# Residual sums by TensorE in PSUM, a norm as a diagonal product, and a last block in fp32

## The edit

The residual (`plus`) is brought into PSUM by a product with the identity, and the network's result is turned onto it by products with the identity that accumulate, so that the next norm reads its statistics from PSUM. In both mixtures the last block is not split: its rows multiply the fp32 weights directly, with tokens as output rows, into the same banks. Norm 3's reciprocal root is spread to a diagonal matrix by ScalarE, and a product with it adds the normed tiles to `x` in PSUM; norm 4 reads them there, and VectorE copies the sum to SBUF later. The routers' logits are computed with tokens as rows.

```diff
-    def tensor_logits(self, pe, ident):
-        (gh, gl), out = self.gates, self.core.bank67[0:18, 0, :]
-        pe.matmul(out, gh, self.X.Xh[:, :], start=True, stop=False)
-        pe.matmul(out, gl, self.X.Xh[:, :], start=False, stop=False)
-        pe.matmul(out, gh, self.X.Xl[:, :], start=False, stop=True).then_inc(self.lt_done, 1)
-        pe.wait_ge(self.lt_ready, 1)
+    def tensor_logits(self, pe):
+        (gh, gl), X = self.gates, self.X
         for t in range(T):
-            op = pe.transpose(self.core.bank67[:, 1, 18 * t:18 * t + 18], self.LT[:, P * t:P * t + P], ident[0:18, 0:18])
+            if t % 2 == 0:
+                pe.wait_ge(X.ready, X.count(t // 2))
+            at = slice(P * t, P * t + P)
+            for tokens, gates in ((X.Xh, gh), (X.Xh, gl), (X.Xl, gh)):
+                first = t == 0 and gates is gh and tokens is X.Xh
+                op = pe.matmul(self.core.bank67[:, 0, 18 * t:18 * t + 18], tokens[:, at], gates, start=first,
+                               stop=tokens is X.Xl, skip_group_check=True)
         op.then_inc(self.logits_done, 1)
...
     def scalar(self, act):
         E, EX = self.E, self.EX
-        act.wait_ge(self.lt_done, 1)
-        act.activation(self.LT[:, :], self.core.bank67[0:18, 0, :], ACT.Copy).then_inc(self.lt_ready, 1)
...
+        def natural(t):
+            pe.wait_ge(self.h_ready, f0 + self.F)
+            return pe.matmul(self.natural_tile(t), b["h"][:, (self.F - 1) % 2, P * t:P * t + P],
+                             self.blocks[-1]["d"], start=self.plus is None and t % 2 == 0, stop=False,
+                             skip_group_check=True)
+
+        def begin_sum():
+            self.plus_ready(pe)
+            for h in range(2):
+                pe.matmul(self.natural_bank(h)[:, 0:HALF], ident[:, :], self.plus[:, 2 * h:2 * h + 2, :], start=True,
+                          stop=False, skip_group_check=True)
+
+        def turn_onto(h):
+            pe.wait_ge(self.y_ready, 2 * self.n + h + 1)
+            for t in (2 * h, 2 * h + 1):
+                op = pe.matmul(self.natural_tile(t), b["y"][:, P * t:P * t + P], ident[:, :], start=False, stop=True,
+                               skip_group_check=True)
+            op.then_inc(self.turned, 1)
...
         pe.wait_ge(self.sg_ready, f0 + self.F - 1)
-        for f, fillers in zip((self.F - 2, self.F - 1), self.fillers):
-            c.keep_busy(pe, c.bank01[:, self.F % 2, :], fillers)
-            down(f)
-        if self.apart:
-            pe.wait_ge(self.apart_scaled, T)
+        pe.wait_ge(self.hm_ready, f0 + self.F - 1)
+        if not self.natural:
+            begin_sum()
+            down(self.F - 2)
+            down(self.F - 1)
+            while_copied()
+            for h in range(2):
+                turn_onto(h)
+            return
+        if self.plus is None:
+            c.keep_busy(pe, self.natural_bank(0), 2)
+        else:
+            begin_sum()
+        down(self.halved - 1)
+        self.natural_ready(pe)
         for h in range(2):
-            pe.wait_ge(self.y_ready, 2 * self.n + h + 1)
-            for i in range(2):
-                at = HALF * h + P * i
-                op = pe.transpose(c.bank67[:, h, P * i:P * i + P], b["y"][:, at:at + P], ident[:, :])
-            op.then_inc(self.turned, 1)
+            for t in (2 * h, 2 * h + 1):
+                natural(t)
+            turn_onto(h)
...
             def _(pe):
                 pe.wait_ge(sem("busy_set"), 1)
-                core.keep_busy(pe, core.bank67[:, 1, :], 12)
+                core.keep_busy(pe, core.bank67[:, 1, :], 14)
...
-                ffns[0].tensor(pe, lambda eng: eng.wait_ge(lo_done, n_la), ident)
-
+                def seed_mid(h):
+                    pe.matmul(core.bank01[:, h, 0:HALF], ident[:, :], x[:, 2 * h:2 * h + 2, :], start=True, stop=False,
+                              skip_group_check=True)
+                pe.wait_ge(biased, 2)
+                ffns[0].tensor(pe, lambda eng: eng.wait_ge(lo_done, n_la), ident, lambda: seed_mid(0))
+                seed_mid(1)
                 loaded(pe, "mask")
                 for k in range(NCK):
                     kv[1].tensor_keys(pe, k)
-                for k in range(NCK):
-                    kv[1].tensor_values(pe, k)
-                pe.wait_ge(ffn_added, 2)
-                core.keep_busy(pe, core.bank67[:, 0, :], 17)
+
+                for t in range(T):
+                    pe.wait_ge(norms[3].normed, 3 * T + t + 1)
+                    pe.wait_ge(rstd_spread, t + 1)
+                    pe.matmul(mid[t], spread_rstd[:, t, :], x1[:, t, :], start=False, stop=True, skip_group_check=True)\
+                      .then_inc(mid_done, 1)
+                kv[1].tensor_values(pe, 0)
+                core.keep_busy(pe, core.bank45[:, 1, :], 5)
 
                 norms[4].tensor(pe, ident, lambda eng: None)
-                core.keep_busy(pe, core.bank01[:, 0, :], 4)
-                for h in range(2):
-                    pe.wait_ge(halves[1].ready, halves[1].count(h))
-                routers[0].tensor_logits(pe, ident)
+                kv[1].tensor_values(pe, 1)
+                routers[0].tensor_logits(pe)
 
                 def first_mixture(eng):
                     eng.wait_ge(selected, 4)
                     eng.wait_ge(lo_done, n_moe0)
                     eng.wait_ge(kv[1].v_stored, 2 * NCK)
+                    eng.wait_ge(mid_kept, 2)
                     eng.wait_ge(kv[1].k_ready, 2 * NCK)
...
-                for k in range(NCK):
-                    kv[1].scalar_keys(act, k)
+                kv[1].scalar_keys(act, 0)
+                for t in range(T):
+                    act.wait_ge(norms[3].rstd_ready, 3 * T + 2 * (t // 2) + 2)
+                    act.activation(spread_rstd[:, t, :], ident[:, :], ACT.Copy, scale=norms[3].buf["rstd"][:, t:t + 1])\
+                       .then_inc(rstd_spread, 1)
+                kv[1].scalar_keys(act, 1)
...
                 ffns[0].vector(dve)
-                dve.wait_ge(x1_affine, 1)
-                norms[3].vector_statistics(dve, ffn_sum(0, x1, x1))
-
+                norms[3].vector_statistics(dve, ffn_sum(0))
                 for t in range(T):
                     dve.wait_ge(norms[3].aggr_done, 3 * T + t + 1)
-                    dve.scalar_tensor_tensor(out=x1[:, t, :], in0=x1[:, t, :], scalar=norms[3].buf["meanvar"][:, t, 0:1],
-                                             in1=g2_all, op0=ALU.subtract, op1=ALU.mult).then_inc(ln2_scaled, 1)
-                dve.wait_ge(biased, 2)
-                for t in range(T):
-                    dve.wait_ge(ln2_scaled, t + 1)
-                    dve.wait_ge(norms[3].rstd_ready, 3 * T + 2 * (t // 2) + 2)
-                    dve.scalar_tensor_tensor(out=x[:, t, :], in0=x1[:, t, :], scalar=norms[3].buf["rstd"][:, t:t + 1],
-                                             in1=x[:, t, :], op0=ALU.mult, op1=ALU.add)\
-                       .then_inc(norms[3].normed, 1)
-                norms[4].vector_statistics(dve, lambda t: dve.wait_ge(norms[3].normed, 3 * T + t + 1))
+                    dve.scalar_tensor_tensor(out=x1[:, t, :], in0=norms[3].src(t), scalar=norms[3].buf["meanvar"][:, t, 0:1],
+                                             in1=g2_all, op0=ALU.subtract, op1=ALU.mult).then_inc(norms[3].normed, 1)
+                norms[4].vector_statistics(dve, lambda t: dve.wait_ge(mid_done, t // 2 * 2 + 2))
                 norms[4].vector_apply(dve)
                 halves_vector(dve, halves[1], norms[4])
+                for h in range(2):
+                    dve.tensor_copy(x[:, 2 * h:2 * h + 2, :], core.bank01[:, h, 0:HALF]).then_inc(mid_kept, 1)
                 for k in range(NCK):
                     kv[1].vector_values(dve, k)
                 routers[0].vector(dve)
                 ffns[1].vector(dve)
-                dve.wait_ge(ffns[1].apart_added, 1)
-                norms[5].vector_statistics(dve, ffn_sum(1, x, x))
+
+                def keep(h):
+                    dve.tensor_copy(x[:, 2 * h:2 * h + 2, :], ffns[1].natural_half(h)).then_inc(ffn_added, 1)
+                norms[5].vector_statistics(dve, ffn_sum(1))
+                keep(0)
                 norms[5].vector_apply(dve)
+                keep(1)
...
-                for t in range(T):
-                    ffn_sum(2, x, x)(t)
+                last_sum(0)
+                last_sum(1)
```

More of the change, by code:

```diff
@@ L159, in __init__ @@
         self.h = core.sb("ffn_h", [P, 2, N])
-        self.logitsT = self.h[0:18, 0, :]
         self.la = [a[:, N * i:N * i + N] for i in range(4)]
@@ L194, in vector_statistics @@
             wait_source(t)
-            dve.bn_stats(stats[:, t, :], self.src[:, t, :]).then_inc(self.stats_done, 1)
+            dve.bn_stats(stats[:, t, :], self.src(t)).then_inc(self.stats_done, 1)
             if t >= 1:
@@ L818, in __init__ @@
             core.comb = sb("comb", [P, T, P])
-        self.C, self.LT = core.comb, core.shared.logitsT
+        self.C = core.comb
```

(122 more changed lines are left out.)

4 lines of the change are left out of this document (2 added, 2 removed).

## The computation

```python
def _L0_attn_ref(x, ...):                      # linear attention, with two norms inside
    ...
    x = layer_norm(x + attn, g1, b1)
    ffn = (silu(x @ Wg + bg) * (x @ Wu + bu)) @ Wd + bd
    return layer_norm(x + ffn, g2, b2)

def _L0_ffn_ref(x, ...):                       # 16 experts of 64, top 2, and a gated shared one of 352
    out = einsum('nef,efd,ne->nd', silu(g) * h, w_down, combine) + shared * sigmoid(x @ shared_gate_w.T)

def _L1_ffn_ref(x, ...):                       # 8 experts of 256, top 2, and a shared one of 256
    out = (shared + routed) / 3

x = x + _L0_xattn_ref(_layernorm(x), ...)
x = x + _L0_attn_ref(_layernorm(x), ...)
x = x + _L0_ffn_ref(_layernorm(x), ...)
x = x + _L1_xattn_ref(_layernorm(x), ...)
x = x + _L1_attn_ref(_layernorm(x))
x = x + _L1_ffn_ref(_layernorm(x), ...)
```

## The kernel as it stood

| | before |
|---|---|
| time, median of 3 runs | 220.44 us (219.59 to 220.86) |
| profiled execution: time | 219.33 us |
| profiled execution: span of the slowest core | 217.5 us (cores: 215.2 to 217.5) |
| TensorE busy, fillers included | 197.6 us (91%) |
| VectorE / ScalarE / GpSimd busy | 148.1 / 118.1 / 80.1 us |
| fillers (L135) | 140, 37.8 us |
| mean granted TensorE clock, slowest core | 0.989 |

### Profiler output for the unedited kernel

One profiled execution on the slowest core, in us unless ns is written; L12 is line 12 of the kernel. 1 busy time (PEld: TensorE's weight loads), 2 busy tenths in 40 slices (PEclk: granted clock), 3 DMA queues, 4 the chain that ended last, 5 costly groups with the idle time before them and its releaser, 6 DMA issues. The chain is left out here.

```text
span 217.5 us, 4336 instructions; the slowest of 8 cores (215.2 to 217.5 us)
## 1 busy us (share of the span) xinstructions
PE 197.6 (91%) x1614; PEld 125.2 (58%) x1614; DVE 148.1 (68%) x383; ACT 118.1 (54%) x218; POOL 80.1 (37%) x83
## 2 busy tenths in 40 slices
PE   8798999899989898999879999988787999999992
PEld 2465667464646366887335666642452768888851
DVE  2468774757459679878445677486655698878871
ACT  2266888275554274674544777637742755454631
POOL 4397779312402249020079755528802000000000
PEclk9799999999999999999999999999999999999998
DMA  6629965400000000000000240000000000000001
GB/s 131 220 81 213 294 185 157 138 0 3 0 0 2 2 3 0 0 0 0 0 3 0 75 139 11 3 0 0 3 3 0 3 2 0 0 0 0 3 2 48
DMA packets 5301, 9.37 MB, mean 43 GB/s; under 512 B 1184, under 2 KB 2592, under 8 KB 5280
## 3 DMA queue, kind: packets, MB, share of 16 engines
q1 hardware_dynamic: 4992, 9.05, 14.9%
q10 hardware_dynamic: 288, 0.05, 0.1%
HBM read 8.83 MB, written 0.26 MB: 42 GB/s over the span
## 5 line engine op out<-in xcount | busy, mean ns | idle before, releaser
L135 PE MATMUL bank<-busy 128*128 128x512 bf16 x140 | 37.8, 400 | 1.0 <-POOL busy L1559 1.0
L1056 ACT ACTIVATE work_a<-bank 128x512 f32<-128x512 f32 (+1 forms) x29 | 17.1, 597 | 23.4 <-PE bank L987 23.4
L1505 POOL TENSOR_TENSOR moe_l<-raw,moe_h 128x768 fp32r<-128x768 f32 (+1 forms) x15 | 26.3, 1762 | 8.9 <-ACT moe_h L1500 8.8
L211 POOL TENSOR_TENSOR rstd<-ve,power 128x2 f32<-128x2 f32 x16 | 11.2, 709 | 47.1 <-DVE ve L189 47.1
L559 DVE TENSOR_REDUCE mneg<-bank 128x8 bf16<-128x1024 f32 x16 | 19.6, 1224 | 8.4 <-PE bank L397 6.2
L1097 DVE TENSOR_TENSOR work_b<-ffn_h,work_b 128x512 fp32r<-128x512 f32 (+2 forms) x32 | 22.9, 716 | 2.2 <-ACT work_b L1050 2.1
L135 PEld LDWEIGHTS bank<-busy 128*128 128x128 bf16 x140 | 13.5, 103 | 15.5 <-issue 4.9
L1050 ACT ACTIVATE work_b<-ffn_h 128x512 fp32r<-128x512 f32 (+2 forms) x32 | 20.0, 626 | 4.3 <-DVE ffn_h L1122 3.6
L1108 DVE TENSOR_TENSOR work_a<-work_a,bank 128x512 f32<-128x512 f32 x24 | 16.5, 687 | 7.6 <-PE bank L991 7.4
L419 PE MATMUL bank<-spread,K 64*128 64x256 f32 x128 | 21.1, 408 | 0.0
L329 POOL TENSOR_TENSOR spread<-Q,masks 128x512 f32<-128x512 f32 (+1 forms) x16 | 18.4, 1179 | 4.0 <-DVE spread L329 3.1
(11 more groups left out here) (195 smaller groups left out, 399.2 us busy)
## 6 DMA issues: line engine op xcount, KB each, us to landing
raw<-in_moe_g SPq DMA_DIRECT2D x4, 384.0 KB, 3.9
raw<-in_moe_u SPq DMA_DIRECT2D x4, 384.0 KB, 4.1
raw<-in_moe_d SPq DMA_DIRECT2D x4, 384.0 KB, 3.1
xattn_W<-in_xattn_W SPq DMA_DIRECT2D x2, 320.0 KB, 6.5
rows<-in_rows SPq DMA_DIRECT2D x1, 640.0 KB, 7.3
la_w<-in_la_w SPq DMA_DIRECT2D x1, 533.0 KB, 3.8
ctxT<-in_ctxT SPq DMA_DIRECT2D x2, 256.0 KB, 6.6
raw<-in_moe_g SPq DMA_DIRECT2D x1, 320.0 KB, 7.1
```

Of the source, the lines that this page charges most:

```text
L135: pe.matmul(bank, self.busy[:, :], cols(self.busy[:, :], 1, 4), start=True, stop=True)
L1056: act.activation(b["sg"][0:r, f % 2, :], c.bank01[0:r, f % 2, :], ACT.Silu, bias=0.0 if k["bg"] is None else k["bg"]).then_inc(self.sg_rea ...
L1505: pool.tensor_tensor(lo, w, f32(hi), ALU.subtract).then_inc(lo_done, 1)
```

## Measured

Faster: a run takes 2.6% less time than it did.

The kernel after takes 214.90 us (median of 4; 214.33 to 215.18), the kernel before 220.65 us beside it. The ratio is 0.974, 95% interval 0.970 to 0.979. The profiled execution's slowest core has a span of 212.9 us, against 217.5 us. All ratios in this document leave out executions in which one die ran at a clearly lower mean clock (0.88 to 0.95); the medians of time do not.

A forecast was written before the change was run, and what follows sets the result against it. The prediction took a serial chain over VectorE, ScalarE, GpSimd and TensorE, not TensorE alone, as the limit in the changed stages. 1.5 + 2.2 + 1.25 + 0.6 = 5.5 us, less 0.3 us, gave 215.2 us, 8 in 10 between 213.6 and 217.8.

The forecast's parts named there:

- End of the second mixture: Kernel's end: the last block's two splits go, four fp32 products of about 0.24 us each come in; net about 1.5 us saved.
- End of the first mixture: After the first mixture the sums also leave the path to the statistics, copies in a wait replace them: about 2.2 us saved.
- Linear attention to first mixture: Both sums (0.8 us) and four multiply-adds of 1.14 us go, but products wait for spread copies: 1.25 us left as gain.
- strongest way to a slower kernel: Spread copies, middle copies and serial fp32 products cost more than the waits replaced, in three places: 222 us; slower 0.03.
- Second router: ScalarE's copy (0.60 us) and four transposes (0.42 us) go, twelve short products replace three long: net 0.6 us saved.
- GpSimd's later bias sum: Ahead of the second attention, GpSimd's bias sum comes later: 0.3 us taken off the gain.

## Review

### Why the prediction was right

The forecast was 215.2 us, and 214.9 us was measured. The main cause of the gain is the one that was argued, work taken off the serial chains between TensorE's stages, above all at the ends of the two mixtures. With only the last blocks split again the kernel took 218.3 us against 214.9: ScalarE's rounding, VectorE's rest and three late products are worth 1.5 us at each end. But that the total was met so closely was partly luck: two effects that the forecast left out, about 2 us gained at the start and 1.5 us lost to TensorE's clock, nearly cancel.

- *End of the second mixture, 1.5 us forecast.* Measured 1.34 us from the second router's read to the last sum. The last block's fp32 products save 1.54 us. With that block split again the end took 6.38 us against 6.17 us in the kernel before, so the rest of the change gives 0.21 us back; the sum is then turned by accumulating products (1.16 us for four tiles) in place of transposes (0.71 us).
- *End of the first mixture, 2.2 us forecast.* Measured 2.21 us on a core with an unfallen clock. 1.49 us of it goes when the last block is split again. The other 0.72 us lies between the copy of the mixture's sum and the next norm's scaling, 3.94 us in the kernel before and 3.22 us in that run: the residual sums no longer stand before the statistics.
- *Linear attention to first mixture, 1.25 us forecast.* Measured 1.17 us to the router's read. The account of it was only half right. It credited the dropped sums and the diagonal product, which applies the linear attention's last norm on TensorE, and the diagonal product brings nothing. With that norm scaled on VectorE in SBUF again, and fillers that keep the clock up in both, the next norm started 0.06 us earlier and the router read 0.64 us earlier, since the copies of the middle sum no longer stood before it on VectorE; up to the norm behind the mixture 0.45 us of this is left. The forecast had named the copies that the product needs as part of its strongest way to a slower kernel; here they outweighed it by that much. The gain stands without the product: up to the next norm's scaling it took 6.92 us in that run against 7.90 in the kernel before, where the two sums were dropped, and from there to the router's read 3.84 us against 4.67, where the logits became shorter.
- *Second router, 0.6 us, and GpSimd's later bias sum, 0.3 us lost.* Together 0.3 us was forecast, and the stretch from the norm behind the first mixture (norm 5) to the second router's read gave 0.45 us. It divides at the first scaling of the next norm: 0.24 us lost ahead of it, where GpSimd's later sum stands, and 0.69 us gained behind it, at the router. How much of the loss is that sum's is not shown; norm 5's scaling, now read from PSUM, takes 1.39 us in place of 1.28.
- *Left out: TensorE's clock ahead of the first mixture.* The change drops 21 fillers there for 5, makes the logits short, and leaves a pause of 0.81 us. On six of eight cores the granted clock then fell to about half (0.55 and 0.59 in two stretches of 2 us on one of them), and that core took 1.53 us longer. With four fillers in the pause no core fell, and the kernel took 213.3 us. A pause of 0.68 us at this place in the kernel before did no harm; that it takes the missing fillers as well is likely, but no run put them back without filling the pause.
- *Left out: the two more fillers at the start.* They were shown in the diff and not counted. The kernel before with those two alone took 218.7 us against 220.8. With 12 fillers the clock fell on single cores at the first transposes, behind an idle spell, and since the slowest core sets the time, one such core in eight is enough. Why one core fell and another with as long an idle spell did not stays open.

The terms add up: 5.16 us off the path, less 1.53 us for the fallen clock, plus about 2 us at the start, is 5.6 us, and 5.75 us was measured. The 2 us are those of the kernel before; in the changed kernel the same two fillers gave 0.9 us, not clear of the noise. Two kernels without either fall are a cleaner test: from the kernel before with 14 fillers at the start, 218.7 us, to the changed kernel with the pause filled, 213.3 us, it is 5.4 us, where the path gave 5.16. On the clock the Trainium skill, "TensorE: Matmul & The Clock Gate", section "What's actually happening", says that a block which watches how busy the array has lately been sets its clock. The traces agree: the falls, to 0.55 and 0.57, came after an idle or thinly used TensorE, and fillers removed them.

### What to carry to other kernels

When work leaves a serial chain, look at what it leaves behind on TensorE: a shorter wait with fewer and shorter products can cost clock in the stage after it, and the records by core show it where the slowest core alone does not. Price every line of the diff, also those that look like housekeeping: two fillers at the start gave about 2 us in the kernel before, and the most elaborate part, the diagonal product, gave nothing. Before moving an operation to another engine, see whether what has to follow it, here a copy out of PSUM, lands in the queue that ends last.

### What the hardware showed that was not expected

The same program with the same pause of 0.81 us ran on at full clock on two cores and fell to half on six, 0.55 in the stretch from 76 to 78 us on core 5. At the start, with 12 fillers, an idle spell of 1.66 us ended in a fall on one core (0.61 from 8 to 12 us) and in none on another of the same run, which stayed at 1.00; with 14 fillers even 2.12 us did not end in one. A product of 512 columns, which followed its predecessor after 0.23 us, followed after 0.43 us while the clock was down (76.62 to 77.05 on core 5).
